# Pairwise field products: the next tile's x through the stores' queue, its transposes two quads later

**Trace summary.** The page is one execution under the profiler, slowest core; times in us unless marked ns, Lnnn a source line. Parts: engine busy times, 40 slices in busy tenths (PEclk is TensorE's granted clock), DMA queues, the critical chain, the costliest instruction groups (busy, mean ns, idle before and its releaser), DMA issues.

```text
span 1361.6 us, 17290 instructions
## 1 busy us (share of the span) xinstructions
PE 1080.4 (79%) x5376; PEld 647.7 (48%) x5376; DVE 876.8 (64%) x1152; ACT 329.2 (24%) x321; POOL 603.6 (44%) x262
## 2 busy tenths in 40 slices
PE   8888877977878878779877788777887778877782
PEld 5554544544445545445444355444454444544451
DVE  6676656765666766667656667566676656756572
ACT  3222222222222322222222122222222222322220
POOL 3454344543444544445444445434454334543442
PEclk9898889988899888899888898888988889988896
DMA  9999999999999999999999999999999999999997
GB/s 383 431 427 421 430 420 424 425 421 428 423 425 423 421 420 425 419 418 402 418 414 429 413 392 411 415 410 411 414 392 414 424 415 393 416 391 423 415 419 301
DMA packets 53002, 562.18 MB, mean 413 GB/s; under 512 B 5888, under 2 KB 5888, under 8 KB 12032
## 3 DMA queue, kind: packets, MB, share of 16 engines
q1 hardware_dynamic: 48528, 529.55, 92.6%
q10 hardware_dynamic: 4464, 32.51, 5.9%
HBM read 41.94 MB, written 520.09 MB: 413 GB/s over the span
## 4 chain that ended last, share of the span: by engine, by line
DMA 55%; PE 30%; POOL 5%; issue 3%; ACT 2%; SPq 1%; DVE 1%; POOLq 0%; DVEq 0%
DMA out<-stage 54%; PE products L299 27%; POOL stage L243 5%; PE products L287 3%; ACT stage L274 2%; SPq L218 1%; DVE stage L361 1%; DMA x_rows<-x 0%; DVEq L359 0%; POOLq L138 0%; SPq L217 0%; POOLq L238 0%; POOLq L241 0%; POOLq L166 0%
## 5 line engine op out<-in xcount | busy, mean ns | idle before, releaser
L299 PE MATMUL products<-w,x_turned 64*128 64x512 f32 (+7 forms) x4864 | 1005.7, 550 | 237.9 <-DVE stage L361 231.8
L361 DVE TENSOR_TENSOR stage<-products,x_rows 128x1024 f32<-128x1024 f32 (+4 forms) x1152 | 876.8, 829 | 458.7 <-DMA out<-stage 313.4
L243 POOL TENSOR_TENSOR stage<-stage,x_rows 128x1024 f32<-128x1024 f32 x256 | 602.9, 2360 | 733.8 <-ACT stage L274 733.8
L299 PEld LDWEIGHTS products<-w,x_turned 64*128 64x128 f32 x4864 | 581.1, 198 | 605.0 <-DVE stage L361 328.7
L274 ACT ACTIVATE stage<-products 128x1024 f32<-128x1024 f32 x256 | 262.3, 1025 | 947.6 <-PE products L299 538.1
L287 PEld LDWEIGHTS products<-identity,x_rows 128*128 128x128 f32 x512 | 66.6, 162 | 81.1 <-DVE stage L361 50.4
L287 PE MATMUL products<-identity,x_rows 128*128 128x128 f32 x512 | 82.4, 313 | 16.4 <-DMA x_rows<-x 14.5
L252 ACT ACTIVATE x_turned<-products 128x1024 f32<-128x1024 f32 x64 | 65.7, 1027 | 58.2 <-PE products L287 57.6
L252 ACT ACT_TABLE_LOAD x1 | 1.3, 1283 | 0.7 <-PEq L384 0.7
L233 POOL TENSOR_SCALAR_AFFINE_SELECT identity<-identity 128x128 f32<-128x128 f32 x1 | 0.3, 294 | 0.2 <-POOL identity L231 0.2
L231 POOL MEMSET identity<- 128x128 f32 x1 | 0.2, 205 | 0.3 <-POOLq L384 0.3
## 6 DMA issues: line engine op xcount, KB each, us to landing
out<-stage SPq DMA_DIRECT2D x32, 2944.0 KB, 23.8
out<-stage SPq DMA_DIRECT2D x32, 1952.0 KB, 24.7
out<-stage SPq DMA_DIRECT2D x32, 1824.0 KB, 26.3
out<-stage SPq DMA_DIRECT2D x32, 1696.0 KB, 26.0
out<-stage SPq DMA_DIRECT2D x32, 1568.0 KB, 26.5
out<-stage SPq DMA_DIRECT2D x32, 1440.0 KB, 20.5
out<-stage SPq DMA_DIRECT2D x32, 1312.0 KB, 20.4
out<-stage SPq DMA_DIRECT2D x32, 1184.0 KB, 18.3
```

The source lines that it names most:

```text
L243: nc.gpsimd.tensor_tensor(here, here, x_of(h, buffer, "both", step * PLACES, PLACES), MULT) \
L299: done = nc.tensor.matmul(products[:, slot, half, place * EMBED:place * EMBED + n], x_turned[rows, buffer, TURNED_AT[i // 2], :], w[rows, ...
L361: done = nc.vector.tensor_tensor(stage_of(h, kind, step * PLACES + place, places), products_of(slot_of(buffer, n), kind, place, places), x ...
```

**Starting point.**

| | before |
|---|---|
| time, median of 3 runs | 1367.14 us (1367.13 to 1368.69) |
| profiled execution: its time | 1363.42 us |
| profiled execution: its span | 1361.6 us |
| busy: PE, DVE, POOL, ACT | 79%, 64%, 44%, 24% |
| DMA, mean over the span | 413 GB/s |
| share of 16 engines: stores' queue q1, ScalarE's queue q10 | 92.6%, 5.9% |
| chain that ended last: DMA, PE, POOL | 55%, 30%, 5% |

**Reference program.**

```python
PAIRS = list(combinations(range(32), 2))          # 496 pairs (i, j), i < j
v_i = feature_emb[:, idx_i, :]                    # feature_emb: 4096 x 32 x 64, float32
v_j = feature_emb[:, idx_j, :]
proj = einsum('bpe,pfe->bpf', v_i, W)             # W: 496 x 64 x 64, float32
return proj * v_j                                 # 4096 x 496 x 64
```

**Modification.** SyncE issues the load of the next tile's x at the top of a tile, ahead of the tile's first store and after the same two waits that ScalarE had; ScalarE issues nothing more. The two turns stand before quads 6 and 7, where they stood before 4 and 6.

```diff
-TURN_BEFORE = (4, 6)
+TURN_BEFORE = (6, 7)
...
         @block.sync
         def _(sp):
             def tile(t, buffer, first, last):
+                steps = order(last)
+                if not last:
+                    if not first:
+                        sp.wait_ge(step_multiplied, t * VECTOR_STEPS)
+                        sp.wait_ge(copy_multiplied, t * VECTOR_STEPS)
+                    sp.dma_start(x_rows[1 - buffer][:, :], x[bass.ds((t + 1) * P, P), :]) \
+                        .then_inc(x_landed[1 - buffer], 16)
                 for s, (a, cols, h) in enumerate(STORES):
-                    steps = order(last)
...
             def tile(t, buffer, first, last):
                 steps = order(last)
-                if not last:
-                    if not first:
-                        act.wait_ge(step_multiplied, t * VECTOR_STEPS)
-                        act.wait_ge(copy_multiplied, t * VECTOR_STEPS)
-                    act.dma_start(x_rows[1 - buffer][:, :], x[bass.ds((t + 1) * P, P), :]) \
-                        .then_inc(x_landed[1 - buffer], 16)
                 for n, at in enumerate(steps):
```

**Outcome.** About level: a run takes 0.36% more time than it did.

The kernel became slower by 0.36%: 1366.59 us (median of 20 runs, 1361.56 to 1372.90) against 1363.52 us for the kernel before (20 runs, 1354.35 to 1368.69), ratio 1.0036 with a 95% interval of 1.0020 to 1.0053. The ratios in this document are not the quotients of the medians, which lie 0.1 to 0.3% lower throughout (1.0022 here). The profiled execution after took 1371.95 us, with a span of 1370.2 us; it is one of the slower of the 20, so the two traces differ by 8.6 us where the medians differ by 3.1 us.

The account below looks back on a forecast made before the run. The prediction took the DMA engines to bound the kernel. A regained engine rate was to save 0.4 us a tile, some 12 us, giving 1355 us, between 1340 and 1369 us.

Parts of the forecast that it names:

- The engines bound the kernel and the bytes do not change: DMA engines in every steady stretch: share 1.00 and bytes unchanged, so compute matters only if the store queue runs dry.
- Some 12 us come back when stores no longer run beside x: DMA engines during x's load: rate rises from about 393 towards 427 GB/s, returning 0.4 us a tile, some 12 us.
- The queue never runs dry: Store queue: stores wait about 20 us from issue to landing, tile 15's ending store 23.03 us, so work is always queued.
- The last store lands 2.5 us sooner: End of a tile: no longer sharing engines with x's 1.05 MB, the last store lands about 2.5 us earlier.
- x is in time and the later transposes cost less than is gained: TensorE: over 5 us of work remains before the transposes when x lands; moving them adds under 2 us behind the landing.
- the way to a slower kernel that the prediction named: TensorE waits for x at quad 6, delaying the last store: some 0.3 us a tile lost, about 1376 us; slower: 0.12.
- the 28 us that the prediction took as the most to be had: DMA engines: at 427 instead of 393 GB/s, 11.5 us become 10.6 us, 0.9 us a tile over 31 loads.

**Why the prediction was wrong.**

The forecast was 1355 us, 12 us below the 1367.14 us of the three runs known then; over 20 runs the kernel before takes 1363.52 us, and the kernel after took 1366.59 us, 0.36% slower (ratio 1.0036, interval 1.0020 to 1.0053). The time lies within the stated 1340 to 1369 us only because that range also covered a slower kernel; the direction was wrong.

The main cause: with x in the stores' own queue, each DMA engine switches from the last store straight to the load, and there packets take longer. The last store's went from 876 to 949 ns and x's own from 323 to 381 ns, together 33.5 us of an engine's time (4096 packets of each kind on 16 engines).

- *The engines bound the kernel and the bytes do not change.* That holds: packets filled 99.3% of the span after.
- *Some 12 us come back when stores no longer run beside x.* In amount that held: the packets of the four stores that had run beside x got shorter, from 346 to 324 ns for the shortest, 13.8 us in all. In mechanism it did not, so the agreement is luck. The prediction took the loss for the price of two streams side by side. But of the 16.1 us by which the packets of these stores stood above their commonest times before, 11.7 us lay in 569 packets that took over 1.5 times as long as is common, about one for each of the 496 times that an engine came to a load. It was the arrival of x and not its company that cost, and the price went where x went. The rows had a hint: with x in flight the dip was deepest at its start, 324 GB/s, and the rate was back at 436 GB/s with x still under way. So the failing step is that x behind the last store was priced at the bare rate, as if a load behind a store cost what a store costs, and the switch was put at nothing: it cost +33.5 us there, less the 13.8 us is 19.7 us, and the pages give 19.4 us more packet time.
- *The queue never runs dry.* That was wrong for most engines. In the mean they stood idle 20.4 us before and 9.6 us after; the dry spells took up about half of the extra packet time, and the two profiled spans differ by 8.6 us (the medians of 20 runs by 3.1 us). A landing time of 20 us for a whole store hides this, since a store has landed only when its slowest engine is done. Before, three engines finished the last store 4.8 to 10.6 us behind the median; after, four came 7.9 to 11.8 us behind it.
- *The last store lands 2.5 us sooner.* It landed 0.8 us sooner (23.0 us after issue against 23.8), since its own packets got longer.
- *x is in time and the later transposes cost less than is gained.* x was in time: TensorE waited 5.8 us for it in the whole run, so the way to a slower kernel that the prediction named, a wait for x at quad 6, is not the one that came. The transposes added about 1 us a tile behind the landing, under the 2 us allowed but no less than the 0.8 us gained. They did not make the kernel slower: with only the transposes moved it took 1358.39 us (ratio 0.9989, interval 0.9964 to 1.0015); with only the queue changed it took 1362.91 us (ratio 1.0030, interval 1.0008 to 1.0053), TensorE's new wait of 284.5 us for x included. The loss is the queue's.

That it takes a load, and not just more bytes at that place in the queue, was shown by a store of the same megabyte in x's place: last-store packets of 882 ns and 1357.84 us (ratio 0.9986, interval 0.9955 to 1.0017). The store packets stretched are mostly those ahead of x: with x moved ahead of the last store, that store's packets were back at 874 ns and those of the quad-7 store, now ahead of x, rose from 324 to 345 ns.

The same run with a store tells how much there was to gain at this place. Without any load, one DMA engine still finished each last store 11.8 us behind the other fifteen in the mean, and just before the next last store was issued those fifteen had run dry (a share of 0.07); about 1358 us was left, 0.14% below the kernel before by the ratio. So the 28 us that the prediction took as the most to be had were not to be had here, even with the loads gone. That the laggard sets these 1358 us is read from the trace; no run takes it away.

The Trainium skill, "DMA: Bandwidth & Descriptors", section "Queues, rings and completion order", says that an engine goes round-robin between the queue rows that have work, at packet granularity. The trace before agrees: x packets and store packets alternate on the engines while x is in flight (8192 and 8448 bytes in turn around 630 us), and x lands in 11.5 us where stores take about 20. The Trainium skill, in the same page's section "Latency and other measured facts", says that two of the sixteen engines are usually slower in traces and guesses, calling it not certain, at contention for the rings of descriptors that GpSimd's path uses. A laggard is what the run with a store in x's place shows too, 11.8 us, but with all of its stores issued by SyncE; which engine it is the trace does not tell.

What stays open: what in the engine lengthens the packet ahead of a load, why x's own packets grow over the whole load (349 to 434 ns in each of their eight places, where 309 is common), and why one engine lags. The price is not one of a shared queue alone: before, with x in a queue of its own, the packet ahead of its arrival also took about twice its time, only that packet was shorter. Cutting the last store so that a 2 KB packet stands ahead of x gave 1363.10 us against 1367.00 us for the changed kernel beside it, in the right direction, but the short packets cost 9.3 us of their own, so the law of the stretch is not settled.

**What to carry to other kernels.**

When a load moves into a stream of stores, price the switch as well as the bytes: look in the trace at the packets just ahead of the load and at the rate in the 2 to 4 us in which it arrives, not at the mean over its whole flight. Long packets ahead of a load grew more than short ones did here (18.7 us in all for 23552-byte packets, 5.4 us for 8448-byte ones, though with the short ones ahead x's own packets took 5.9 us more). And where a full buffer must land before it is written again, look for the DMA engine that finishes last: with a store in x's place the packets took 20.7 us an engine less than after the change, and 16.3 us of the span were idle time.

**What the hardware showed unexpectedly.**

- In one tile of each kernel, the store packet right ahead of a load took about twice its common time on most engines: 606 to 634 ns for 319 before, 1573 to 1735 ns for 874 after.
- One DMA engine of the sixteen finished each last store 11.8 us behind the rest, in the mean, when the DMA engines moved nothing but stores.
- Store packets of 2048 bytes took either 84 or 154 ns, about half of them each.
- TensorE waiting 284.5 us for x left the kernel no slower than the whole change (1362.91 us; ratios 1.0030 and 1.0036).
